# Mamba-2 mixer on 8 Trainium2 cores: one running sum of squares, SiLU by ScalarE's own table, and D times x added by VectorE

**Profiler page.** One profiled execution on the slowest core, in us unless ns is written; L12 is line 12 of the kernel. 1 busy time (PEld: TensorE's weight loads), 2 busy tenths in 40 slices (PEclk: granted clock), 3 DMA queues, 4 the chain that ended last, 5 costly groups with the idle time before them and its releaser, 6 DMA issues.

```text
span 2585.8 us, 35992 instructions; the slowest of 8 cores (2571.1 to 2585.8 us)
## 1 busy us (share of the span) xinstructions
PE 2414.8 (93%) x13120; PEld 1136.0 (44%) x13120; DVE 994.8 (38%) x1660; ACT 1046.4 (40%) x1480; POOL 211.8 (8%) x433
## 2 busy tenths in 40 slices
PE   3898998899999979997799999999999999999998
PEld 1454444444444434443344444444444444444443
DVE  1767767888888871435310010010110100101003
ACT  1344446767676761014433333333333334222320
POOL 1000010011001000000000000000000010000000
PEclk9999998999999989998999999999999999999999
DMA  9633466677767654765434434434434437637556
GB/s 156 101 54 63 76 110 148 135 159 139 155 135 157 138 124 72 139 116 143 101 73 82 79 69 81 80 69 81 82 68 79 82 68 130 144 66 151 99 110 244
DMA packets 96285, 281.65 MB, mean 109 GB/s; under 512 B 11120, under 2 KB 19568, under 8 KB 94064
## 3 DMA queue, kind: packets, MB, share of 16 engines
q0 software_dynamic: 51024, 177.56, 40.0%
q1 hardware_dynamic: 45088, 101.79, 14.5%
HBM read 431.28 MB, written 25.56 MB: 177 GB/s over the span
## 4 chain that ended last, share of the span: by engine, by line
PE 76%; DVE 13%; issue 4%; ACT 4%; DMA 2%; DVEq 0%; POOL 0%; ACTq 0%; SPq 0%; POOLq 0%
PE pb L603 17%; PE pb L574 17%; PE pb L576 17%; PE pb L271 14%; PE pb L516 8%; DVE AR L619 6%; DVE AR L768 2%; DVE AR L625 2%; ACT AR L995 2%; DMA XT<-x_prev 1%; PE pb L393 1%; PE pb L314 1%; DMA s_dram<-AR 1%; PE pb L416 0%; ACT AR L983 0%
## 5 line engine op out<-in xcount | busy, mean ns | idle before, releaser
L574 PE MATMUL pb<-AR 128*128 128x512 bf16 x2048 | 778.0, 380 | 1.8 <-ACT AR L1129 1.8
L576 PE MATMUL pb<-AR 128*128 128x512 bf16 x2048 | 777.9, 380 | 0.0
L271 PE MATMUL pb<-AR 128*128 128x512 bf16 x2048 | 460.4, 384 | 0.0
L1179 ACT ACTIVATE AR<-pb 128x512 bf16<-128x512 f32 x128 | 76.3, 597 | 575.7 <-PE pb L576 575.7
L574 PEld LDWEIGHTS pb<-AR 128*128 128x128 bf16 x2048 | 200.8, 98 | 244.8 <-issue 4.3
L576 PEld LDWEIGHTS pb<-AR 128*128 128x128 bf16 x2048 | 200.7, 98 | 242.3 <-issue 1.9
L271 PEld LDWEIGHTS pb<-AR 128*128 128x128 bf16 x2048 | 199.9, 99 | 232.4 <-issue 10.2
L619 DVE SCALAR_TENSOR_TENSOR AR<-AR,convw_sb 128x1024 f32<-128x1024 bf16 x192 | 246.7, 1285 | 70.5 <-ACT AR L983 53.8
L516 PE MATMUL pb<-AR,XT 128*128 128x512 bf16 x1024 | 226.5, 385 | 5.9 <-DMA AR<-wop 5.9
L271 PE MATMUL pb<-XT,AR 128*128 128x512 bf16 x1024 | 228.8, 382 | 0.0
L603 PE MATMUL pb<-AR,XT 128*128 128x512 bf16 x1024 | 223.5, 381 | 3.7 <-ACT AR L1171 3.7
(11 more groups left out here) (157 smaller groups left out, 1986.8 us busy)
## 6 DMA issues: line engine op xcount, KB each, us to landing
AR<-whs POOLq DMA_DIRECT2D x64, 512.0 KB, 8.4
AR<-ab_dram SPq DMA_DIRECT2D x64, 512.0 KB, 8.0
AR<-wg POOLq DMA_DIRECT2D x64, 512.0 KB, 5.7
AR<-wu POOLq DMA_DIRECT2D x64, 512.0 KB, 7.6
AR<-wd POOLq DMA_DIRECT2D x64, 512.0 KB, 11.4
AR<-wgt POOLq DMA_DIRECT2D x32, 512.0 KB, 6.3
AR<-ea_dram SPq DMA_DIRECT2D x64, 256.0 KB, 6.0
AR<-wop POOLq DMA_DIRECT2D x32, 512.0 KB, 5.3
```

The costliest lines, as they stand in the source:

```text
L271: mm = t.matmul(pb[bank][:, :], w[:, kc * 128:(kc + 1) * 128], x[:, kc * T + half * 512: kc * T + (half + 1) * 512], start=(kc == 0), stop ...
L574: t.matmul(pb[m % 4][:, :], wg3[:, kc, :], xqTr[:, kc, jg * 512:(jg + 1) * 512], start=(kc == 0), stop=(kc == NKC - 1))
L576: mm = t.matmul(pb[4 + m % 4][:, :], wu3[:, kc, :], xqTr[:, kc, jg * 512:(jg + 1) * 512], start=(kc == 0), stop=(kc == NKC - 1))
L1179: s.activation(sgev[m % 4][:], pb[m % 4][:, :], AF.Silu).then_inc(slu.h, slu.up(m))
```

**Starting point.**

| | before |
|---|---|
| median of 3 runs | 2585.44 us (2584.84 to 2789.11) |
| the profiled execution's own time | 2587.35 us |
| its span, slowest core | 2585.8 us |
| TensorE busy | 2414.8 us, 93% |
| VectorE busy | 994.8 us, 38% |
| ScalarE busy | 1046.4 us, 40% |
| 40 to 340 us (preceding tokens), TensorE busy | 278.1 us of 300 |
| 960 to 1000 us (end of the mixer), TensorE busy, granted clock | 31.8 us of 40, 0.79 |

**Task.**

```python
proj = hidden_states @ in_proj_w.T                     # 2048 -> 4096 gate, 4352 hbc, 64 dt
gate, hbc, dt = jnp.split(proj, [INTER, INTER + CONV_DIM], axis=-1)
hbc = silu(causal_conv4(hbc) + conv_b)                 # 4 taps over time, per channel
hs, Bm, Cm = jnp.split(hbc, [INTER, INTER + G * N], axis=-1)
dt = softplus(dt + dt_bias)
# scan over time, 64 heads of 64 channels, state 64 x 128:
#   state = state * exp(dt * A) + (dt * xt) * Bt ;  y = state . Ct
y = ys + D[None, None, :, None] * hs
y = y * silu(gate)
y = y * rsqrt(mean(y * y) + EPS) * norm_weight
x = layernorm(x + y @ out_proj_w.T)
# then an FFN with ternary weights and quantised x: layernorm(x + (silu(g) * u) @ sign(W_d).T)
```

**Change tried.** Own tokens: the state products of a block go between the two halves of the next projection of x, into the banks of y (4 and 5); y comes after the next gate projection; the transposes come last. VectorE adds D times x from `hs_v` as it reads y from PSUM into `yd`, and multiplies by the gate in a second pass; the copy of the state to bf16 is VectorE's. All sums of squares accumulate in one PSUM bank over the 32 blocks, and ScalarE reads it. Both SiLUs are ScalarE's Silu function in one pass (`g_v` has two buffers), with a tiny Silu ahead of them; the weights of the convolution are no longer halved. ScalarE's decay work is split into Relu (a block ahead) and Exp. The first four weight tiles of the output projection are used for four token tiles each before the last y. For the preceding tokens only SiLU changes. The small helpers (`pe_hs`, `act_hs`, `act_evac` take a half as argument) and the removed `dve_silu`, `pool_mix` and `act_tanh` are left out here; `act_relu` and `act_exp` are the two parts of `act_decay`.

```diff
--- before.py
+++ after.py
...
+        if q > NOC:
+            t.wait_ge(xp_rd.h, xp_rd.at(q - 1))
+        elif q > 0:
             t.wait_ge(xw_rd.h, xw_rd.at(q - 1))
-        elif q > NOC:
-            t.wait_ge(rec.h, rec.at((q - NOC - 1, 6, 1)))
-            if q > NOC + 1:
-                t.wait_ge(acd.h, acd.at(q - NOC - 2))
         for c in range(NTT):
             mm = t.transpose(pt6[:, c * 128:(c + 1) * 128], hs_v[q % 2][:, c * 128:(c + 1) * 128], ident[:])
         mm.then_inc(trf.h, trf.up(q))
...
-            t.wait_ge(s0e.h, s0e.at(NOC - 1))
             t.wait_ge(tv.h, tv.at((1, "bt")))
         for c in range(NTT - 1):
-            bank, k = (7, c) if c < 4 else (6, c - 4)
-            mm = t.matmul(pb[bank][:, k * 128:(k + 1) * 128], BT[:, c * 128:(c + 1) * 128],
-                          Xw[oc % 2][:, c * 128:(c + 1) * 128],
-                          start=(c == 0 or c == 4 and oc == 0), stop=(c in (3, 6)))
+            if c in (0, 4) and oc > 0:
+                t.wait_ge(ydr.h, ydr.at((oc - 1, c // 4)))
+            elif c in (0, 4):
+                t.wait_ge(tv.h, tv.at(("g0", c // 4)))
+            mm = t.matmul(pb[4 + c // 4][:, c % 4 * 128: c % 4 * 128 + 128], BT[:, c * 128:(c + 1) * 128],
+                          Xw[oc % 2][:, c * 128:(c + 1) * 128], start=(c in (0, 4)), stop=(c in (3, 6)))
         mm.then_inc(dsf.h, dsf.up(oc))
...
     def pe_ss(t, oc):
 
         t.wait_ge(sqr.h, sqr.at(oc))
-        if oc + 1 < NOC:
-            t.wait_ge(xw_rd.h, xw_rd.at(NOC + oc + 1))
+        if oc == 0:
+            t.wait_ge(s0e.h, s0e.at(NOC - 1))
         for tt in range(NTT):
-            mm = t.matmul(pb[6][:, 384 + tt:385 + tt], sq[:, tt * 128:(tt + 1) * 128], ones_b[:],
-                          start=(tt == 0), stop=(oc == NOC - 1 and tt == NTT - 1))
+            mm = t.matmul(pb[7][:, tt:tt + 1], sq[:, tt * 128:(tt + 1) * 128], ones_b[:],
+                          start=(oc == 0 and tt == 0), stop=(oc == NOC - 1 and tt == NTT - 1))
         mm.then_inc(ssf.h, ssf.up(oc))
 
     def pe_y(t, oc):
 
-        t.wait_ge(dg_rd.h, dg_rd.at(oc))
+        t.wait_ge(xp_rd.h, xp_rd.at(NOC + oc))
         t.wait_ge(sbf.h, sbf.at(oc))
         for j in range(2):
             t.wait_ge(mm_rd.h, mm_rd.at((oc, j)))
             t.wait_ge(ce_rd.h, ce_rd.at((oc, j)))
         for half in range(2):
-            if oc > 0:
-                t.wait_ge(ygr.h, ygr.at((oc - 1, half)))
-            else:
-                t.wait_ge(tv.h, tv.at(("g0", half)))
-            t.matmul(pb[4 + half][:, :], diag[oc % 2][:], hs_v[oc % 2][:, half * 512:(half + 1) * 512],
-                     start=True, stop=False)
-            for k in range(4):
-                c = half * 4 + k
-                for j in range(2):
+            for j in range(2):
+                for k in range(4):
+                    c = half * 4 + k
                     o = pb[4 + half][j * 64:(j + 1) * 64, k * 128:(k + 1) * 128]
                     t.matmul(o, Xp[oc % 2][:, c * 128 + j * 64: c * 128 + j * 64 + 64],
-                             E_v[j][:, c * 128:(c + 1) * 128], start=False, stop=False)
+                             E_v[j][:, c * 128:(c + 1) * 128], start=(k == 0), stop=False)
                     mm = t.matmul(o, Sbf[:, c * 128 + j * 64: c * 128 + j * 64 + 64],
                                   cea[j][:, c * 128:(c + 1) * 128], start=False, stop=(k == 3))
             mm.then_inc(yf.h, yf.up((oc, half)))
...
-        for oc in range(NOC):
-            pe_gate(t, oc)
-            if oc == 0:
-                pe_s0(t, NOC - 1)
-            else:
-                pe_y(t, oc - 1)
-            pe_xt(t, NOC + oc)
-            if oc + 1 < NOC:
-                pe_hs(t, NOC + oc + 1)
+        pe_gate(t, 0)
+        pe_s0(t, NOC - 1)
+        pe_xt(t, NOC)
+        for oc in range(NOC - 1):
+            pe_hs(t, NOC + oc + 1, 0)
+            pe_ds(t, oc)
+            pe_hs(t, NOC + oc + 1, 1)
             if oc > 0:
                 pe_ss(t, oc - 1)
-            pe_ds(t, oc)
+            pe_gate(t, oc + 1)
+            pe_y(t, oc)
+            pe_xt(t, NOC + oc + 1)
+        pe_outproj_head(t, 0)
+        pe_ds(t, NOC - 1)
+        pe_outproj_head(t, 1)
+        pe_ss(t, NOC - 2)
+        pe_outproj_head(t, 2)
+        pe_outproj_head(t, 3)
         pe_y(t, NOC - 1)
-        t.wait_ge(rec.h, rec.at((NOC - 1, 6, 1)))
-        t.wait_ge(acd.h, acd.at(NOC - 2))
         pe_ss(t, NOC - 1)
         pe_outproj(t)
...
+    def pe_outproj_head(t, n):
+
+        for tt in range(4):
+            pe_op_unit(t, n, tt)
+
     def pe_outproj(t):
-        for n in range(28):
+        for n in range(4):
+            for tt in range(4, NTT):
+                pe_op_unit(t, n, tt)
+        for n in range(4, 28):
...
-        if q >= NOC:
-            v.tensor_mul(by_head(Xp[q % 2]), by_head(pt6), heads(dt_own, oc))
         v.tensor_mul(by_head(Xw[q % 2]), by_head(pt6),
                      heads(w_own if q >= NOC else w_prev, oc)).then_inc(xw_rd.h, xw_rd.up(q))
+        if q >= NOC:
+            v.tensor_mul(by_head(Xp[q % 2]), by_head(pt6), heads(dt_own, oc)).then_inc(xp_rd.h, xp_rd.up(q))
...
-    def dve_acc(v, oc):
-        v.wait_ge(ssf.h, ssf.at(oc))
-        v.wait_ge(acd.h, acd.at(oc - 1))
-        v.tensor_add(acc8[:], acc8[:], pb[6][:, 384:392]).then_inc(acd.h, acd.up(oc))
+        v.wait_ge(rec.h, rec.at((oc, 6, 1)))
+        if oc > 0:
+            v.wait_ge(yf.h, yf.at((oc - 1, 1)))
+        v.tensor_copy(Sbf[:], S32[:]).then_inc(sbf.h, sbf.up(oc))
 
     def dve_y(v, oc):
         for half in range(2):
             b = slice(half * 512, (half + 1) * 512)
             v.wait_ge(yf.h, yf.at((oc, half)))
+            if oc > 0:
+                v.wait_ge(ygr.h, ygr.at((oc - 1, half)))
+            v.scalar_tensor_tensor(yd[:, b], hs_v[oc % 2][:, b], dcol[:, oc:oc + 1], pb[4 + half][:, :],
+                                   ALU.mult, ALU.add).then_inc(ydr.h, ydr.up((oc, half)))
+        for half in range(2):
+            b = slice(half * 512, (half + 1) * 512)
             v.wait_ge(g_rd.h, g_rd.at((oc, half)))
+            v.wait_ge(ydr.h, ydr.at((oc, half)))
             if oc > 0:
                 v.wait_ge(sqr.h, sqr.at(oc - 1))
                 v.wait_ge(yn_rd.h, yn_rd.at(oc - 1))
-            v.scalar_tensor_tensor(yg[:, b], pb[4 + half][:, :], 0.5, g_v[:, b],
-                                   ALU.mult, ALU.mult).then_inc(ygr.h, ygr.up((oc, half)))
+            v.tensor_mul(yg[:, b], yd[:, b], g_v[oc % 2][:, b]).then_inc(ygr.h, ygr.up((oc, half)))
+
+    def dve_yn(v, oc):
         v.wait_ge(ygr.h, ygr.at((oc, 1)))
         v.tensor_scalar(y_of(oc), yg[:], nw_sb[:, oc:oc + 1], None, ALU.mult).then_inc(yn_rd.h, yn_rd.up(oc))
-
-    def dve_gate(v, oc):
-        for half in range(2):
-            b = slice(half * 512, (half + 1) * 512)
-            v.wait_ge(tg.h, tg.at((oc, half)))
-            if oc > 0:
-                v.wait_ge(ygr.h, ygr.at((oc - 1, half)))
-            v.scalar_tensor_tensor(g_v[:, b], thg[:, b], 1.0, pb[2 + half][:, :],
-                                   ALU.add, ALU.mult).then_inc(g_rd.h, g_rd.up((oc, half)))
 
     def dve_mix(v, oc):
         for j in range(2):
             if oc == 0:
                 v.wait_ge(hs_rd.h, hs_rd.at("C"))
+            else:
+                v.wait_ge(yf.h, yf.at((oc - 1, 1)))
...
+        dve_hs(v, NOC)
         dve_xw(v, NOC - 1)
         dve_s0(v, NOC - 2)
+        dve_s0(v, NOC - 1)
         for oc in range(NOC):
             if oc > 0:
-                dve_rec(v, oc - 1)
-            if oc > 1:
-                dve_acc(v, oc - 2)
-            dve_hs(v, NOC + oc)
-            dve_hs_silu(v, NOC + oc)
+                dve_y(v, oc - 1)
+            dve_xw(v, NOC + oc)
             if oc > 0:
-                dve_y(v, oc - 1)
-            else:
-                dve_s0(v, NOC - 1)
-            dve_xw(v, NOC + oc)
-            dve_gate(v, oc)
+                dve_yn(v, oc - 1)
             dve_mix(v, oc)
-        dve_rec(v, NOC - 1)
-        dve_acc(v, NOC - 2)
+            dve_rec(v, oc)
+            if oc + 1 < NOC:
+                dve_hs(v, NOC + oc + 1)
         dve_y(v, NOC - 1)
-        dve_acc(v, NOC - 1)
+        dve_yn(v, NOC - 1)
...
+    def act_hs_silu(s, q):
+        s.wait_ge(tap.h, tap.at((q, 2)))
+        if q >= 2:
+            s.wait_ge(trf.h, trf.at(q - 2))
+        if q >= NOC + 2:
+            s.wait_ge(ydr.h, ydr.at((q - NOC - 2, 1)))
+        s.activation(hs_v[q % 2][:], u_v[q % 2][:], AF.Silu).then_inc(hs_rd.h, hs_rd.up(q))
+
...
-    def act_state(s, oc):
-        s.wait_ge(rec.h, rec.at((oc, 6, 1)))
-        if oc > 0:
-            s.wait_ge(yf.h, yf.at((oc - 1, 1)))
-        s.copy(Sbf[:], S32[:]).then_inc(sbf.h, sbf.up(oc))
-
     def act_gate(s, oc):
         for half in range(2):
             s.wait_ge(gf.h, gf.at((oc, half)))
-            if oc > 0:
-                s.wait_ge(g_rd.h, g_rd.at((oc - 1, half)))
```

(178 more changed lines are left out.)

25 lines of the change are left out of this document (3 added, 22 removed).

**Effect.** Faster: a run takes 3.6% less time than it did.

| | before | after |
|---|---|---|
| median | 2586.22 us | 2492.85 us |
| ratio after to before | | 0.964 (95% interval 0.9618 to 0.9662) |
| the profiled execution's span, slowest core | 2585.8 us | 2491.1 us |
| clock granted to TensorE, that core | 0.981 | 0.987 |

The kernel is 3.6% faster, 93 us. The highest times of both kernels (2789 and 2692 us) are executions in which some cores got a lower clock; all comparisons here leave such executions out.

The account below looks back on a forecast made before the run. It took TensorE, 91% busy and waiting 1.6 us a block for SiLU, as the bound, with VectorE nearly as full afterwards. Gains of 43, 10 and 3 us sum to 56 us, giving 2530 us, 8 in 10 between 2503 and 2570.

Parts of the forecast that it names:

- The forecast's sum: Whole kernel: 43 us from own blocks, 10 us at the mixer's end, 3 us from the earlier half; 56 us in all.
- 43 for the own blocks: Own half's channel blocks: each falls from 18.4 to 17.0 us, 1.4 us times 31 blocks, 43 us.
- 10 for the end of the mixer: End of the mixer: sixteen units of output projection fill most of TensorE's waits of 7.5 and 5.7 us, gaining 10 us.
- 3 for the preceding tokens: Earlier half: it loses the same SiLU passes, but TensorE has little idle time there; estimated gain 3 us.
- the diagonal matmuls: Own blocks, TensorE: taking them off saves 0.4 to 0.8 us a block.
- the state products between the two halves of the projection: Own blocks: products move ahead of half a projection and 7 us of gate projection, so recurrence and convolution run behind matmuls.
- TensorE's floor: Own blocks: TensorE's least time falls to about 16.2 us a block.
- VectorE, 15.4 us busy plus gaps: Own blocks: VectorE stays near 15.4 us busy plus gaps between dependent passes, about 16.5 us a block.
- 18.4 us a block: Own blocks before the change: 25 blocks take 460 us, 18.4 us each, the forecast's starting point.
- strongest counter-case: Own blocks: VectorE, ScalarE and table loads form a new chain, 0.5 us more a block, 2601 us; chance of slower 0.04.

**Why the forecast of 2530 us was too high.**

The main cause of the gain: in the own tokens' blocks TensorE hardly waits any more (1.7 us in 26 blocks, where it had waited 40.1 us in 25), because every loop through the other engines was cut to about TensorE's own 16.2 us of work a block (14.9 for projections, products, squares and transposes, 1.3 for y). The block went from 18.6 to 16.4 us, which is 65 of the 98 us on core 0. Neither of the two single edits that were tried in the old kernel does it; each loop must be short. Putting one part back at a time shows what each would cost:

| put back alone in the new kernel | own block, us | time, us |
|---|---|---|
| nothing | 16.4 | 2492.9 |
| diagonal matmul for D times x | 17.1 | 2513.6 |
| state products behind both halves of the projection | 17.7 | 2531.8 |
| tanh and VectorE's multiply for the SiLU (and no tiny Silu ahead) | 17.7 | 2547 to 2549 |
| Relu right ahead of Exp | 19.6 | 2588.4 |

The four differences sum to over 200 us, more than twice the gain, since a block takes the longest of its loops and not their sum. The same holds from the other side: Silu alone put into the old kernel gave 2592.0 us against 2587.1, though it won 18 us for the preceding tokens, and early products alone gave 2567.4.

A small part of the 65 us is TensorE's granted clock. In the kernel before, core 0, it fell four times in this stretch for 3.4 us from its full level (2.4 GHz) to half of it (1.2 GHz), each time within or right behind a wait of 1.8 us for the transposes' input. One such fall, and the same stretch of the kernel after (columns: window, its length, busy PE, PEld, DVE, ACT, POOL, granted clock, DMA share, GB/s):

```profile
656.00:659.40 3.40, 3.40 (x12) 1.17 (x10) 3.29 (x5) 3.25 (x7) 0.00 (x0) 0.50 0.38 72
```

```profile
364.00:885.00 521.00, 516.17 (x3764) 267.26 (x3761) 465.35 (x918) 457.93 (x897) 39.24 (x92) 1.00 0.78 161
```

A block with a fall took 19.8 or 19.9 us, nearly all others 18.2 to 18.5, so the four falls cost about 6 us. The first block of the stretch took 20.5 us, and the clock was at half until 400 us there. Without these blocks the gain is that of the median block, 18.3 to 16.4 us, 57 of the 65 us.

The forecast's sum was 56 us: 43 for the own blocks, 10 for the end of the mixer and 3 for the preceding tokens. Measured on core 0: 65, 12 and 15.5, and 5 around the first own block that the other cores do not show.

Point by point:

- The forecast said that the diagonal matmuls are worth 0.4 to 0.8 us a block. Right: 0.7 us (17.13 against 16.43) when they alone are put back, 21 us in all, and y itself went from about 1.8 us in the old kernel to 1.3 in the new one. It is in the change's title, and the smallest of the four parts that were put back.
- It said that the state products between the two halves of the projection let recurrence and convolution run behind matmuls. Right: with them late again VectorE waits 2.2 us a block and the kernel takes 39 us more.
- It said that TensorE's floor falls to about 16.2 us a block, which held, but that VectorE, 15.4 us busy plus gaps, would need about 16.5, and it then expected 17.0 us: 43 us for the own half. This is the step that failed, in two places. VectorE is not the limit: it was busy 380.2 us in 420 on core 0, which at 16.4 us a block is 14.9, not 15.4 (the copy of the state costs 0.69 us there and not ScalarE's 1.05, which is most of the difference), and most of its idle time (29.8 of 41 us on the slowest core) is the wait for y, which TensorE makes; without that wait its work and gaps are about 15.3 us. And the last 0.5 us, from 16.5 to 17.0, had no reason given; it is about 15 us of the forecast. The block came to 16.4 us, and the own half gained 65 us on core 0 (62 in the median of the cores).
- It started from 18.4 us a block, 460 us divided by 25. From transposes to transposes core 0 took 18.6, which makes 6 of the missing microseconds.
- It gave the half of the preceding tokens 3 us, since TensorE had little idle time. Mis-sized: 15.5 us. The window from 40 to 340 us had 22 us of TensorE idle, 10.2 us of it the transposes' wait for VectorE's SiLU pass and 8.0 for VectorE's copy of the transposed B at the start; after, these are 4.0 and 4.3. With tanh and VectorE's multiply put back, 14 of the 15.5 us came back.
- It gave the end of the mixer 10 us. Measured 11.8 on core 0 (13.7 in the median): the wait of 7.5 us for the last state copy is gone; of 5.7 us of waits for the last squares 3.6 stand.
- Its strongest counter-case, a new loop of VectorE and ScalarE with the table loads that costs 0.5 us a block more than before, is not what this kernel met, but it is real: the old kernel with Silu alone has it (19.2 us a block), and so has the new one with Relu ahead of Exp (19.6 us). What keeps the new kernel out of it is that the 4.8 us of Relu moved to where ScalarE has to wait for the convolution, 4.4 us a block when Relu is not there. The forecast did not weigh this edit at all.

The Trainium skill, page "ScalarE: Activation LUTs", section "What ACT_TABLE_LOAD costs", puts each switch at about 1.28 us for the load and 1.38 us of drain, 2.66 us in all. By that page two switches would cost about 5.3 us a block, as an estimate. The trace does not agree: in one block of the new kernel the gate's activation ends at 654.06 us, the load runs from 654.07 for 1.28 us, and Exp starts at 655.37, so a switch costs 1.31 us. The measurement decides.

What stays open: about 0.2 us a block between TensorE's 16.2 and the 16.4 measured. TensorE's idle time ahead of the transposes, up to 0.4 us in a block and 2.7 us in 26, makes half of it; what sets the rest no run tells.

**What to carry to other kernels.**

Before pricing a change by the work it moves, write down every loop that a repeated block has through the engines (here Silu, Exp, recurrence, convolution; transposes, products, recurrence; VectorE's own sum; TensorE's own sum) and take the longest; a part that shortens a loop below the longest is worth nothing alone. Work that depends on nothing recent, such as Relu of decay rows, belongs into the place where its engine must wait, not ahead of the result that others wait for. An engine that is busy only three quarters of the time can be the one that sets it, if what it does in order lies between two results that others need: with Relu right ahead of Exp, ScalarE was busy 316.9 us of 420 and the block took 19.6 us.

**What the hardware showed.**

- Order of small matmuls. y has 16 matmuls of 64 output channels and 128 columns in each half. With the two heads alternating, as in the kernel before, they took 0.58 us after the diagonal matmul (652.14 to 652.72 us); head by head with the diagonal 0.82 us, and head by head without it 0.66 us a half. A matmul of 512 columns takes 0.216 us (32 in 6.91 us), so 128 columns alone would take 0.054 us, and 16 of them 0.86, as an estimate. I read this as follows: some of those of the two heads, which write different halves of the partitions, run at the same time, and how many depends on the order and on whether a full-width matmul stands between the halves. The order alone was not varied in a run of its own. The Trainium skill, page "TensorE: Matmul & The Clock Gate", section "Part 3: Packing small matmuls — row/col tiling", says that matmuls which use only a part of the array can run concurrently in different tiles of it, tiles beside each other in columns included. The 0.58 us against 0.86 agree with it. With the diagonal in both, the new order costs 0.24 us a half more than the old one; so by this reading the kernel with the diagonal put back pays 0.16 us a half for lost overlap on top of the matmul itself.
- Copying 1,024 columns from f32 to bf16 in SBUF took 0.69 us on VectorE and 1.05 us on ScalarE.
